# Second layer of a macaron block: the past tile's values projected in the gaps of the linear attention, and the order of the heads changed

## The chip, the cores and the metric

The kernel runs as one program on the 8 cores of one Trainium2 chip. Times are microseconds on the device, of the slowest core. A core has a matrix engine (TensorE: PE in the views, its weight loads PEld), VectorE (DVE), ScalarE (ACT), GpSimd (POOL) and SyncE (SP), which here issues the weight transfers. Each works through its own list of instructions in order; semaphores join them.

## The reference

x has 4 sequences of 256 tokens, 256 wide. `_L0_ffn_ref` is a whole transformer layer (RMS norm, causal attention of 16 heads of 128, then a mixture of 16 experts with 6 chosen and a shared one), applied twice with the same weights; between the two stands a linear attention (GLA).

```python
def _L0_attn_ref(x, W_qkv, W_out):                 # GLA
    q, k, v = np.split(x @ W_qkv.T, 3, -1)         # q = phi(q), k = phi(k), phi = elu + 1
    out = q * cumsum(k * v) / (q * cumsum(k) + EPS)
    return out @ W_out.T * HD ** (-0.5)

def _L0_ffn_ref(x, ...):
    h = rmsnorm(x, ln1_w)
    q, k, v = h @ wq, h @ wk, h @ wv               # 16 heads of 128
    attn = softmax(where(causal, q @ k.T / sqrt(HD), -1e9))
    x = x + (attn @ v) @ wo
    t = rmsnorm(x, ln2_w)
    probs = softmax(t @ gate_w.T)                  # top 6 of 16, renormalised
    hh = silu(t @ eg_w) * (t @ eu_w)
    return x + routed(hh @ ed_w) + shared(t)

x = x + 0.5 * _L0_ffn_ref(_layernorm(x), ...)
x = x + _L0_attn_ref(_layernorm(x), ...)
x = x + 0.5 * _L0_ffn_ref(_layernorm(x), ...)
```

## The kernel before

Two cores share a sequence. Each works on two tiles of 128 tokens: tile 0 is the past, tile 1 (`OWN`) is its own. The first layer (L = 0) and the GLA are done for both tiles; in the second layer (L = 1) only the own tile has queries, but keys and values of both are needed. Stages follow each other: attention 0, MoE 0 with the GLA of tile 0 woven into its last units, the GLA of tile 1 and the norms (a stretch where PE has little to do and is fed with idle matmuls, `keep_warm`), attention 1, MoE 1.

Precision: every operand is a pair, high part and rest, and each product is three passes (`product`, `product_beside`). So each result in PSUM is read twice: ACT copies the high part (`qk_high`, `v_high`, `probsT_high`, `context_high`), DVE subtracts to get the rest (`qk_low`, `v_low`, ...).

Weights come in pieces of 128x512 (MoE pieces up to 768 wide) in one fixed order, `ORDER`, made by `weight_schedule`. SP loads a piece into a staging buffer, as far ahead as `FREED_BY` lets it (some nine pieces). Then ACT (`round_weights`, placed at a step of its own list) or POOL (pieces in `POOL_ROUNDS`, L441) rounds the high part into a ring of eight slots, and POOL subtracts for the rest (`split`, L446), always POOL and always in `ORDER`, which then counts `weight_ready`. PE waits for that count (`weights`). In the attention there are per two heads two q/k pieces, one value piece and one output piece.

For L = 1 the first eight attention pieces are split at the end of MoE 0 (steps 14 to 17), and the others in the attention, piece "qk" j + 3 at step j. `wait_for_place` keeps a piece from a ring slot still in use.

PE's attention list (L1229 to L1258) is written by hand: per turn j transposes of the probabilities j - 1, scores j, q/k projection j + 1, context j - 1, a value projection (past or own tile, in turn), output projection j - 2. DVE's (L795 to L819) is: mask and minimum of the scores j, rest of the transposed probabilities j - 1, normalise j (which waits for ACT's exponential j), rest of queries and keys, of the context, of the values. ACT's stands at L548 to L570. Two value products of the past tile (pairs 0 and 1) are already done in the gap (L1413, L1416).

## Time and profile before

| | |
|---|---|
| three runs | 267.44, 267.9, 268.9 us, median 267.9 |
| profiled execution | 267.91 us |
| its span on the slowest core (core 6) | 266.1 us; the cores: 263.2 to 266.1 |
| busy shares | PE 95%, DVE 74%, POOL 64%, ACT 59% |
| transferred | 32.29 MB, mean 121 GB/s |

The span runs from the first to the last instruction of the core; the execution's time has a little more around it. Where a row gives a start and a duration, the distance between two starts on one engine tells what an instruction costs in a full engine; the duration is longer, as instructions overlap at their ends. Brackets at the end of a row give the idle time before it and what ended it. The stages, by the span: attention 0 until about 90, MoE 0 until 155, the gap until 174.4, attention 1 until 232, MoE 1 until the end.

### The profile page before, as it was taken

Reading aid. Unit: us, or ns where it says so; the run is one execution under the profiler, and the core shown is the slowest. Engines: PE = TensorE matmul, PEld = TensorE weight load, DVE = VectorE, ACT = ScalarE, POOL = GpSimd, SP = SyncE. Lnnn points to the kernel's source line nnn. Section 1 sums busy time; section 2 is a strip of 40 time slices with the busy share of each in tenths; the row PEclk is TensorE's granted clock in tenths of the full one; section 3 lists DMA queues with packets and bytes.
Section 4 is the critical chain, followed back from the end, with each engine's and each line's share of the span. In section 5 each row is a group of like instructions: output and inputs, shape, how many; then the busy total and the mean of one; then the engine's idle time right before and its main releaser. Section 6 shows DMA issues by size and latency. Waiting matters only on the chain.

```text
span 266.1 us, 5565 instructions; the slowest of 8 cores (263.2 to 266.1 us)
## 1 busy us (share of the span) xinstructions
PE 253.3 (95%) x1843; PEld 231.6 (87%) x1847; DVE 197.8 (74%) x704; ACT 157.9 (59%) x405; POOL 171.1 (64%) x142
## 2 busy tenths in 40 slices
PE   8699999999998989999999998989999999999995
PEld 2397999999997679999999984588999999599995
DVE  4558888787877599555488988668888888578553
ACT  1549868787855467665547724136677776265551
POOL 1637899999965079999415825021999996067550
PEclk9799999999999999999999999999999999999999
DMA  5954558676454136686522330000455435223000
GB/s 129 299 160 134 151 150 227 174 190 175 117 159 127 67 118 154 184 226 171 177 81 80 120 121 0 2 11 28 120 159 160 118 121 154 87 60 118 2 0 20
DMA packets 16011, 32.29 MB, mean 121 GB/s; under 512 B 1904, under 2 KB 2672, under 8 KB 15984
## 3 DMA queue, kind: packets, MB, share of 16 engines
q1 hardware_dynamic: 15264, 31.41, 41.0%
q10 hardware_dynamic: 720, 0.53, 0.7%
q8 instruction: 15, 0.25, 0.4%
q14 instruction: 12, 0.10, 0.1%
HBM read 31.80 MB, written 0.13 MB: 120 GB/s over the span
## 4 chain that ended last, share of the span: by engine, by line
PE 60%; DVE 24%; ACT 7%; DMA 3%; issue 2%; POOL 2%; ACTq 0%; DVEq 0%
PE bank L1078 40%; PE bank L1223 5%; ACT bank L530 4%; PE bank L1179 4%; DVE QK L740 3%; PE bank L1286 3%; DVE work L775 3%; DMA lnw<-ln_dram 3%; PE bank L1118 2%; PE bank L1190 2%; DVE bank L758 2%; DVE Vl L729 2%; DVE Cl L793 2%; PE bank L1095 2%; DVE work L856 2%
## 5 line engine op out<-in xcount | busy, mean ns | idle before, releaser
L446 POOL TENSOR_TENSOR ring_l<-raw,ring_h 128x512 fp32r<-128x512 f32 (+1 forms) x82 | 115.3, 1421 | 56.3 <-ACT ring_h L500 54.8
L500 ACT ACTIVATE ring_h<-raw 128x512 fp32r<-128x512 f32 (+1 forms) x67 | 45.2, 693 | 0.0
L1078 PE MATMUL bank<-ring_h,hT 128*128 128x256 f32 (+1 forms) x200 | 35.9, 301 | 0.0
L530 ACT ACTIVATE bank<-bank,nmax 128x256 f32<-128x256 f32 (+1 forms) x48 | 19.7, 410 | 25.7 <-DVE nmax L758 25.7
L849 DVE SCALAR_TENSOR_TENSOR work<-work,bank 128x192 f32<-128x192 f32 (+2 forms) x54 | 15.7, 332 | 20.3 <-ACT work L585 20.2
L446 POOL TENSOR_TENSOR kept_l<-raw,kept_h 128x768 fp32r<-128x768 f32 (+3 forms) x18 | 29.8, 1663 | 0.7
L1078 PEld LDWEIGHTS bank<-ring_h,hT 128*128 128x128 f32 x200 | 30.2, 189 | 0.0
L1078 PE MATMUL bank<-hT,ring_h 128*128 128x256 f32 x192 | 28.7, 286 | 0.0
L1078 PE MATMUL bank<-kept_h,hT 128*128 128x384 f32 (+3 forms) x144 | 28.2, 317 | 0.0
L1118 PE MATMUL bank<-zeros 128*128 128x512 bf16 x81 | 24.8, 436 | 1.4 <-DVE zeros L982 1.2
L1078 PEld LDWEIGHTS bank<-hT,ring_h 128*128 128x128 f32 x192 | 25.8, 195 | 0.0
L1179 PE MATMUL bank<-QK 128*128 128x128 f32 (+1 forms) x144 | 24.9, 298 | 0.2 <-DVE QK L748 0.2
L1078 PEld LDWEIGHTS bank<-kept_h,hT 128*128 128x128 f32 x144 | 23.5, 188 | 0.0
L740 DVE TENSOR_TENSOR QK<-bank,QK 128x512 fp32r<-128x512 f32 (+2 forms) x48 | 20.7, 460 | 3.3 <-ACT QK L521 3.3
L1078 PE MATMUL bank<-ring_l,hT 128*128 128x256 f32 (+1 forms) x100 | 22.3, 304 | 0.9 <-DVE Vl L729 0.9
L592 ACT ACTIVATE PT<-bank 128x384 fp32r<-128x384 f32 (+1 forms) x27 | 12.6, 466 | 16.9 <-PE bank L1286 16.8
L585 ACT ACTIVATE work<-bank,half_rstd 128x384 f32<-128x384 f32 (+2 forms) x27 | 14.8, 553 | 12.5 <-PE bank L1078 11.4
L441 POOL TENSOR_SCALAR ring_h<-raw 128x512 fp32r<-128x512 f32 x15 | 9.4, 626 | 17.4 <-PE bank L1078 11.2
L775 DVE TENSOR_SCALAR work<-bank,rinv 128x256 f32<-128x256 f32 (+1 forms) x48 | 19.6, 436 | 1.1
L521 ACT ACTIVATE QK<-bank 128x512 fp32r<-128x512 f32 (+1 forms) x32 | 17.4, 544 | 5.1 <-PE bank L1078 5.0
L1078 PE MATMUL bank<-hT,ring_l 128*128 128x256 f32 x96 | 19.9, 288 | 0.0
L758 DVE CUSTOM_DVE_ANT_0 bank<-bank,mask 128x256 f32<-128x256 f32 (+1 forms) x48 | 17.7, 396 | 2.7 <-PE bank L1179 2.6
(161 smaller groups left out, 614.6 us busy)
## 6 DMA issues: line engine op xcount, KB each, us to landing
raw<-att_dram SPq DMA_DIRECT2D x68, 256.0 KB, 3.1
raw<-gu_dram SPq DMA_DIRECT2D x18, 384.0 KB, 3.4
raw<-dn_dram SPq DMA_DIRECT2D x10, 384.0 KB, 3.3
raw<-gu_dram SPq DMA_DIRECT2D x4, 256.0 KB, 3.0
raw<-dn_dram SPq DMA_DIRECT2D x2, 256.0 KB, 3.5
raw<-gu_dram SPq DMA_DIRECT2D x1, 368.0 KB, 3.8
raw<-gu_dram SPq DMA_DIRECT2D x1, 352.0 KB, 6.0
mask<-mask_dram ACTq DMA_DIRECT2D x1, 192.0 KB, 7.7
```

What stands on the lines that cost most here:

```text
L446: nc.gpsimd.tensor_tensor(lo, raw_place(n), hi.bitcast(F32), ALU.subtract)\
L500: nc.scalar.activation(place(piece)[0], raw_place(n), ACT.Copy).then_inc(act_rounded, 1)
L521: nc.scalar.activation(QKh[:, 512 * (g % 2):512 * (g % 2) + qkn], qk_bank(g)[:, 0:qkn], ACT.Copy).then_inc(qk_hi, 1)
L530: last = nc.scalar.activation(score_bank(g)[:, a:b], score_bank(g)[:, a:b], ACT.Exp, bias=nmax[:, q:q + 1], scale=-1.0, accum_out=rsum[:, ...
L585: nc.scalar.activation(tanh_t[u % 2][:, 0:width(u)], gate_bank(u), ACT.Tanh, scale=half_rstd[:, t:t + 1])\
L740: return v.tensor_tensor(QKl[:, a + o:a + o + n], qk_bank(g)[:, o:o + n], QKh[:, a + o:a + o + n].bitcast(F32), ALU.subtract)
L758: return v.tensor_tensor_reduce(out=score_bank(g)[:, a:b], in0=score_bank(g)[:, a:b], in1=added[:, a:b], scale=-SCALE, scalar=3.0e38, op0= ...
L775: last = v.tensor_scalar(probs[g % 2][:, a:b], score_bank(g)[:, a:b], rinv[:, q:q + 1], None, ALU.mult)
L849: made = [wrote(v.scalar_tensor_tensor(tanh_t[u % 2][:, o], tanh_t[u % 2][:, o], 1.0, gate_bank(u)[:, o], ALU.add, ALU.mult)) for o in halves]
L1078: last = nc.tensor.matmul(o, a, b, start=start and n == 0, stop=stop and n == len(hi + lo) - 1, skip_group_check=not (start and stop))
L1118: nc.tensor.matmul(idle[:, :], zeros[:, 0:P], zeros[:, :], start=True, stop=True)
L1179: last = nc.tensor.matmul(score_bank(g)[:, a:a + keys], part(qk, P * m, P)[q], part(qk, qn, keys)[k], start=n == 0, stop=q == 1, skip_grou ...
```

## The change

The past tile's values of all eight pairs of heads are projected before or at the very start of attention 1: pair 0 between the GLA's transposes and its output product, pairs 1 to 4 after that product, pairs 5 and 6 after the transposes of the own tile, pair 7 inside the start of the attention. The value pieces for it are a new kind of piece, "past", loaded in MoE 0 in the steps where the first eight attention pieces were; they are loaded and split again later for the own tile. Three attention pieces are split by POOL in a new part, "gap", the rest in the attention, where POOL now rounds only every second output piece and ACT the others. The rest of a past value is made by a matmul with minus the identity in PSUM and a second copy by ACT, no longer by DVE. In the loop of layer 1 PE takes scores before transposes, projects queries and keys two heads ahead, and projects values only in even turns; DVE normalises head j - 1 at the start of turn j. Work buffers are laid out anew.

```diff
 START, POOL_START = 4, 2
+GAP_PIECES = 3
+PAST_V_BEFORE = 5
+PAST_V_AFTER = [0, 0, 0, 0, 1, 2, 5, 6]
...
-                where = ("moe", 0, 14 + n // 2) if n < RING else at[piece]
+                where = ("gap", 1, 0) if n < GAP_PIECES else at[piece]
             plan.setdefault(where, []).append(("att", L, *piece))
+    for p in range(PAIRS):
+        plan.setdefault(("moe", 0, 14 + p // 2), []).append(("past", p))
...
-               | {p for w in SCHEDULE if w[:2] == ("att", 1) for p in SCHEDULE[w] if p[2] in ("wv", "wo")})
+               | set(SCHEDULE["gap", 1, 0])
+               | {p for w in SCHEDULE if w[:2] == ("att", 1) for p in SCHEDULE[w] if p[2] == "wo" and p[3] % 2 == 0})
...
+        with nc.sbuf_tensor("past_pairs", [P, 2048], F32R) as past_pairs:
+            pass
+        moe_work = sb("moe_work", 2048)
...
+        minus = sb("minus", P, F32R)
...
+        past_v = [[past_pairs[:, 512 * n + 256 * k:512 * n + 256 * k + 256] for k in range(2)] for n in range(4)]
+        past_v += [[a[:, 256 * n:256 * n + 256] for a in (GKh, GKl)] for n in range(2)]
+        past_v += [[a[:, 512 * n:512 * n + 256] for a in (Vh, Vl)] for n in range(2)]
...
+        def past_v_bank(p): return bank[(5, 6, 0, 1, 5, 6, 5, 6)[p]][:, 0:256]
...
-            return ring_place(ATT_PIECES * L + ATT_ORDER.index((kind, n)))
+            return ring_place(ATT_ORDER.index((kind, n)))
...
-            early = {(0, 0): 0, (1, 0): 1, (0, 1): 2}
...
+            return v_made(L, p, OWN) + 1
...
+            elif piece[0] == "past":
+                eng.wait_ge(down_done, piece_units(0, ROLLED[-1]) + 1)
             elif piece[0] == "att":
-                r = ATT_PIECES * piece[1] + ATT_ORDER.index(piece[2:])
+                L, r = piece[1], ATT_ORDER.index(piece[2:])
                 if r < RING:
+                    after(eng, past_v_done, L * (r + 1))
                     return
-                if r < ATT_PIECES + RING and piece[1]:
-                    eng.wait_ge(down_done, piece_units(0, ROLLED[-1]) + 1)
-                    return
-                L, old = divmod(r - RING, ATT_PIECES)
-                kind, n = ATT_ORDER[old]
+                kind, n = ATT_ORDER[r - RING]
...
-            next_at = POSITION[SCHEDULE[min(w for w in SCHEDULE if w[:2] == ("att", 1))][0]]
+            next_at = POSITION[SCHEDULE["gap", 1, 0][0]]
...
+            def past_v_high(p):
+                act.wait_ge(past_v_done, p + 1)
+                nc.scalar.activation(past_v[p][0], past_v_bank(p), ACT.Copy).then_inc(past_v_hi, 1)
+
+            def past_v_low(p):
+                act.wait_ge(past_v_rest, p + 1)
+                nc.scalar.activation(past_v[p][1], past_v_bank(p), ACT.Copy).then_inc(past_v_ready, 1)
...
+                else:
+                    past_v_low(PAIRS - 2)
                 qk_high(1)
+                if L == 1:
+                    past_v_high(PAIRS - 1)
                 round_weights("att", L, -1)
                 exponentials(0)
                 v_high(L, 0, 1)
-                exponentials(1)
...
+                if L == 1:
+                    past_v_low(PAIRS - 1)
...
+                else:
+                    qk_high(2)
+                    round_weights("att", L, 0)
+                    for j in range(1, H + 1):
+                        probsT_high(j - 1)
+                        if j < H:
+                            exponentials(j)
+                        round_weights("att", L, j, slice(0, 1))
+                        if j + 2 < H:
+                            qk_high(j + 2)
+                        if j + 1 < H and (j + 1) % 2 == OWN:
+                            v_high(L, (j + 1) // 2, (j + 1) % 2)
                         context_high(j - 1)
...
+                        round_weights("att", L, j, slice(1, None))
...
-                    v_high(1, 0, 0)
+                    past_v_high(0)
+                    for p in range(1, PAST_V_BEFORE):
+                        past_v_high(p)
+                        past_v_low(p - 1)
                     hT_high(3, 1)
-                    v_high(1, 1, 0)
+                    for p in range(PAST_V_BEFORE, PAIRS - 1):
+                        past_v_high(p)
+                        past_v_low(p - 1)
...
+                else:
+                    v_low(L, 0, 1)
+                    for j in range(1, H + 1):
+                        normalise(j - 1)
+                        if j < H:
+                            masked_scores(j)
+                        if j >= 2:
+                            context_low(j - 2)
+                        if 3 <= j < H and j % 2 == OWN:
+                            v_low(L, j // 2, j % 2)
+                        probsT_low(j - 1)
+                        if j + 1 < H:
+                            qk_low(j + 1)
+                        if j in (2, 3) and j - 2 in QUERY_TILES[L]:
+                            residual(j - 2)
+                    context_low(H - 1)
...
-                    v_low(1, 0, 0)
                     hT_low(3, 1)
-                    v_low(1, 1, 0)
...
+            def project_past_v(p, rest=None):
+                w = weights("past", p)
+                product(past_v_bank(p), [(hT(c, 0, P), part(w, 256 * c, 256)) for c in range(DC)], stop=False,
+                        rest=rest).then_inc(past_v_done, 1)
+
+            def past_v_less_high(p):
+
+                pe.wait_ge(past_v_hi, p + 1)
+                nc.tensor.matmul(past_v_bank(p), minus[:, :], past_v[p][0], start=False, stop=True,
+                                 skip_group_check=True).then_inc(past_v_rest, 1)
...
+                    after(pe, past_v_ready, L * PAIRS)
                     after(pe, ctx_ready, g)
-                    def values(t): return part((Vh, Vl), 512 * (p % 2) + 256 * t + HD * (j % 2), HD)
+                    def values(t):
+                        if L == 1 and t != OWN:
+                            return part(past_v[p], HD * (j % 2), HD)
+                        return part((Vh, Vl), 512 * (p % 2) + 256 * t + HD * (j % 2), HD)
...
+                else:
+                    past_v_less_high(PAIRS - 2)
                 project_qk(1)
+                if L == 1:
+                    pe.wait_ge(past_v_ready, PAIRS - 2)
+                    project_past_v(PAIRS - 1)
                 scores(0)
+                after(pe, past_v_ready, L * (PAIRS - 1))
                 project_v(L, 0, 1)
-                scores(1)
-                project_qk(2)
-                transpose_probs(0)
+                if L == 1:
+                    past_v_less_high(PAIRS - 1)
...
+                else:
+                    project_qk(2)
+                    for j in range(1, H):
+                        scores(j)
+                        transpose_probs(j - 1)
+                        if j + 2 < H:
+                            project_qk(j + 2)
+                        if j >= 2:
+                            project_out(j - 2)
+                        if j + 1 < H and (j + 1) % 2 == OWN:
+                            project_v(L, (j + 1) // 2, (j + 1) % 2)
+                        context(j - 1)
...
+                    pe.wait_ge(minus_ready, 1)
                     gla_turn(1)
-                    keep_warm(2, bank[4])
+                    project_past_v(0, wait_hT_high(3, 0))
                     gla_output(1)
-                    project_v(1, 0, 0, wait_hT_high(3, 0))
-                    keep_warm(12, bank[1])
+                    for p in range(1, PAST_V_BEFORE):
+                        after(pe, past_v_ready, PAST_V_AFTER[p])
+                        project_past_v(p)
+                        past_v_less_high(p - 1)
+                    keep_warm(1, bank[2])
                     transpose_z(3, 1)
-                    project_v(1, 1, 0)
-                    keep_warm(1, bank[1])
+                    for p in range(PAST_V_BEFORE, PAIRS - 1):
+                        after(pe, past_v_ready, PAST_V_AFTER[p])
+                        project_past_v(p)
+                        past_v_less_high(p - 1)
```

## Rows read from the trace of the kernel before

**Rows 1.** Windows: width; busy PE, PEld, DVE, ACT, POOL; granted clock; DMA share; GB/s

```profile
152.00:174.40 22.40, 19.86 (x122) 13.41 (x123) 17.86 (x58) 6.64 (x20) 6.43 (x10) 1.00 0.14 47
...
180.30:228.40 48.10, 47.03 (x384) 45.56 (x386) 41.94 (x159) 33.08 (x96) 36.87 (x35) 1.00 0.44 127
```

**Rows 2.** Chain that ended last: start, duration, what; second attention

```profile
186.82 0.57 ACT bank L530 x2
...
226.98 0.57 ACT bank L530 x2
...
231.64 0.44 DVE Y L826
```

**Rows 3.** Timeline, PE in one head of the second attention: start, duration, what

```profile
202.60 0.61 PE L1179 MATMUL bank<-QK 128*128 128x256 f32 x3
...
203.04 0.34 PE L1089 MATMUL bank<-hT,ring_l 128*128 128x128 f32 x2
...
204.21 0.34 PE L1089 MATMUL bank<-PT,Vl 128*128 128x128 f32 x2
...
204.67 0.40 PE L1078 MATMUL bank<-ring_l,hT 128*128 128x256 f32 x2
...
205.39 0.28 PE L1223 MATMUL bank<-ring_l,Ch 128*128 128x256 f32 x1
...
205.75 0.38 PE L1190 MATMUL bank<-ident,work 128*128 128x128 f32 x2
```

**Rows 4.** The same timeline, DVE

```profile
204.52 0.17 DVE L770 RECIPROCAL rinv<-rsum 128x1 f32<-128x1 f32 x1 [0.35 <-ACT bank L530]
...
205.12 0.61 DVE L740 TENSOR_TENSOR QK<-bank,QK 128x128 fp32r<-128x128 f32 x2
...
206.37 0.42 DVE L729 TENSOR_TENSOR Vl<-bank,Vh 128x256 fp32r<-128x256 f32 x1
...
206.70 0.42 DVE L758 CUSTOM_DVE_ANT_0 bank<-bank,mask 128x256 f32<-128x256 f32 x1
...
207.04 0.42 DVE L783 TENSOR_TENSOR PT<-bank,PT 128x256 fp32r<-128x256 f32 x1
```

**Rows 5.** The same timeline, ACT

```profile
203.92 0.45 ACT L530 ACTIVATE bank<-bank,nmax 128x256 f32<-128x256 f32 x1 [0.66 <-DVE nmax L758]
...
204.41 0.49 ACT L521 ACTIVATE QK<-bank 128x384 fp32r<-128x384 f32 x1
...
204.88 0.28 ACT L545 ACTIVATE Ch<-bank 128x128 fp32r<-128x128 f32 x1
```

**Rows 6.** Timeline, ACT's first rounding in the loop, and POOL there and later

```profile
184.76 0.62 ACT L500 ACTIVATE ring_h<-raw 128x512 fp32r<-128x512 f32 x1
...
185.47 1.29 POOL L446 TENSOR_TENSOR ring_l<-raw,ring_h 128x512 fp32r<-128x512 f32 x1 [7.38 <-ACT ring_h L500]
...
203.71 0.62 POOL L441 TENSOR_SCALAR ring_h<-raw 128x512 fp32r<-128x512 f32 x1
...
204.42 2.63 POOL L446 TENSOR_TENSOR ring_l<-raw,ring_h 128x512 fp32r<-128x512 f32 x2
```

**Rows 7.** Timeline, PE and ACT in the gap ahead of the second attention

```profile
167.21 0.59 PE L1118 MATMUL bank<-zeros 128*128 128x512 bf16 x2
...
167.89 0.48 PE L1078 MATMUL bank<-Vl,Ch 128*128 128x256 f32 x2
...
169.40 2.76 PE L1118 MATMUL bank<-zeros 128*128 128x512 bf16 x12
169.59 0.38 ACT L513 ACTIVATE Vh<-bank 128x256 fp32r<-128x256 f32 x1 [1.85 <-PE bank L1078]
...
172.70 0.63 ACT L489 ACTIVATE hT<-bank,lnw 128x128 fp32r<-128x128 f32 x2 [2.73 <-PE bank L1132]
...
173.59 0.47 PE L1078 MATMUL bank<-ring_l,hT 128*128 128x256 f32 x2 [0.92 <-DVE Vl L729]
...
174.41 0.52 PE L1089 MATMUL bank<-hT,ring_l 128*128 128x128 f32 x2
```

More of the change, by code:

```diff
@@ L143, in weight_schedule @@
     return plan
-PARTS = ("start", 0), ("att", 0), ("moe", 0), ("att", 1), ("moe", 1)
+PARTS = ("start", 0), ("att", 0), ("moe", 0), ("gap", 1), ("att", 1), ("moe", 1)
 SCHEDULE = weight_schedule()
@@ L202, in program @@
         Ch, Cl = sb("Ch", 2 * S, F32R), sb("Cl", 2 * S, F32R)
-        work = sb("work", 3584)
-        probs = [work[:, 768 + 384 * s:768 + 384 * s + 384] for s in range(2)]
-        tanh_t = [work[:, 1536 + WIDEST * s:1536 + WIDEST * s + WIDEST] for s in range(2)]
-        hid_t = [work[:, 2304 + WIDEST * s:2304 + WIDEST * s + WIDEST] for s in range(2)]
-        g_kq, g_r = [work[:, 512 * t:512 * t + 512] for t in range(TILES)], work[:, 1024:1536]
-        g_kv, g_den = work[:, 3072:3328], work[:, 3328:3584]
+        with nc.sbuf_tensor("past_pairs", [P, 2048], F32R) as past_pairs:
+            pass
+        moe_work = sb("moe_work", 2048)
+        work = sb("work", 1536)
+        probs = [work[:, 256 + 384 * s:256 + 384 * s + 384] for s in range(2)]
+        tanh_t = [moe_work[:, 512 + WIDEST * s:512 + WIDEST * s + WIDEST] for s in range(2)]
+        hid_t = [moe_work[:, 1280 + WIDEST * s:1280 + WIDEST * s + WIDEST] for s in range(2)]
+        g_kq, g_r = [moe_work[:, 0:512], work[:, 0:512]], work[:, 512:1024]
+        g_kv, g_den = work[:, 1024:1280], work[:, 1280:1536]
         g_num = g_kv
@@ L284, in place @@
         def place(piece):
-            return {"att": att_place, "moe": moe_place, "gla": gla_place}[piece[0]](*piece[1:])
+            return {"att": att_place, "moe": moe_place, "gla": gla_place, "past": ring_place}[piece[0]](*piece[1:])
         def raw_place(n):
@@ L344, in v_made @@
         def v_made(L, p, t):
-            early = {(0, 0): 0, (1, 0): 1, (0, 1): 2}
-            return H * L + (early.get((p, t), 2 * p + t) if L else 2 * p + t)
+            return H + p if L else 2 * p + t
         def v_made_both(L, p):
-            return max(v_made(L, p, t) for t in range(TILES)) + 1
+            return v_made(L, p, OWN) + 1
         def rounded_before(n, by_pool):
@@ L420, in _ @@
                     source = att_in[ATT_ORDER.index(piece[2:])]
+                elif piece[0] == "past":
+                    source = att_in[ATT_ORDER.index(("wv", piece[1]))]
                 elif piece[0] == "gla":
@@ L508, in _ @@
             nc.scalar.activation(ss[:, 0:1], lnw[:, 0:1], ACT.Exp)
+            nc.scalar.activation(minus[:, :], ident[:, :], ACT.Copy, scale=-1.0).then_inc(minus_ready, 1)
             def v_high(L, p, t):
```

106 lines of the change are left out of this document (58 added, 48 removed).

## The prediction

> **What bounds the kernel now.** I read the stages first. In the second layer's attention loop PE is busy 47.03 of 48.10 us, DVE 41.94, ACT 33.08 and POOL 36.87; in the gap ahead of it (152 to 174.4) DVE 17.86 of 22.40 and PE 19.86, much of it idle matmuls (L1118); the granted clock is 1.00, that is 2.4 GHz, in both [rows 1]. Nothing but these two stages is changed in order, so the chain is read there: an exponential per head, head 3's at 186.82, head 15's at 226.98, which is 40.16 us for 12 heads: 3.29 us a head and one hiccup of 0.64. The sum for the residual follows the last exponential by 4.66 us (231.64) [rows 2].
>
> Why 3.29? One head on PE, by start times: scores, q/k projection 1.17, context 0.46 (0.42 of it its matmuls, the rest a wait), values 0.72, output 0.36, transposes 0.14 [rows 3]. With scores at 3 x 0.12 (three matmuls of the form that takes 0.36 in the output) this is 3.2: PE is nearly full. DVE is the other half. It goes normalise 0.60, queries/keys and context rests 1.25, values' rest 0.33, mask 0.34, then 0.42 for the probabilities' rest, and then waits for ACT's exponential of the same head, which could start only after that mask [rows 4, 5]. POOL takes 0.71 + 2 x 1.31 = 3.33 a head too, but it began the loop with slack: its first rest there started at 185.47 after 7.38 us idle, because eight pieces had been split before the loop [rows 6].
>
> **The change part by part.**
>
> The gap. The past tile's eight value products move out of the loop (two were already in the gap, six in the loop). Each is 6 matmuls of 0.12 = 0.72, plus one matmul with minus the identity, which no row shows; its form (128x128 stationary, 256 columns) is that of the output's, 0.12, and at the pace of a 512-column idle matmul, 0.23, it would be the dearest: for seven in the gap 0 to 0.8 more. The second copy of each product, by ACT from the same bank, I take as dear as the first, 0.38 (0.28, the context's copy of half the columns, to 0.49, the q/k copy of half as many again). PE: pair 0 replaces two idle matmuls and the old first value product, 167.21 + 0.72 = 167.93, where the GLA output began at about 167.9: no cost. Pairs 1 to 4 cost 4 x 0.84 = 3.4 from about 168.65, ending at 172.0 in place of twelve idle matmuls (2.76); with one idle matmul the transposes start at 172.2, as now. ACT has eight extra copies of 0.38 there and reaches the last hT copy (172.70 now) some 0.1 late. Behind it, pair 6 waits until pair 4's rest is copied: hT done 173.43, two copies of 0.38, 174.2, then 0.84, so the first q/k projection starts at 175.05 instead of 174.4 (174.6 counted without the idle matmul ahead of it) [rows 7]. Cost 0.5 to 0.6; between 0 (if pair 6's wait is hidden) and 1.0.
>
> The weights. Eight value pieces are loaded and split a second time. Their splits sit where eight attention pieces sat, so that stage is unchanged and SP's queue, POOL's statistics of the past tile behind them included, keeps its place. The staging area frees in the gap, when no DMA is pressing. What is lost is the head start: only three attention pieces are split in the gap (POOL, 2.0 each, done at about 174.1), and 29 instead of 24 are left. Each then needs ACT 0.62, a start 0.1 later, POOL 1.29 [rows 5, 6], all in ACT's order.
>
> The start of the loop, traced. First and second q/k projections with a minus matmul between them: issued until 177.5. Pair 7: 178.22, its end 0.16 later. ACT copies it (178.8), rounds q/k piece 2 (179.4), POOL's rest lands at 180.75. PE has scores 0, the own value product and the minus matmul until 179.42: it waits 1.3. Projection until 181.92, ends 182.08; ACT's copy 0.49, rounding of piece 3 until 183.2, POOL until 184.55; PE, with scores 1 and transposes 0, wants it at 182.42: it waits 2.1. Projection and context until 186.17. POOL splits the output piece with both its steps (2.0, until 186.5) before q/k piece 4, 187.85; PE wants that at 186.67: it waits 1.2. Projection, output, value, context: scores 3 start at 190.5. Before they start at 186.82 - 1.32 = 185.5 (scores 202.60, exponential 203.92 [rows 3, 5]). The loop begins 5.0 late; 1.1 of it is a q/k projection merely done earlier, repaid at the end.
>
> The loop. Without past values PE has 2.42 in an odd turn, 3.13 in an even one (0.36 + 0.14 + 1.17 + 0.36 + 0.42, and 0.72), 2.78 mean. DVE has 2.86 and 2.53; POOL 2.8, as only every fourth head has its 0.71; ACT about 2.6. By sums a head would take 2.8. But queries two ahead halve the lead of the weights: turn j+1 projects piece j+3, whose rounding stands behind exponential j. From the start of scores j: last matmul ends 0.52, DVE mask to exponential 0.51 (1.08; 1.33 where ACT still rounds the second piece), exponential 0.49, rounding 0.62, POOL 0.09 + 1.29: weight ready at 3.6 to 3.85. In an even turn PE still has 1.17 + 0.36 + 0.72 + 0.42 = 2.65 behind it. The pair takes 3.6 to 3.85 + 2.65 = 6.25 to 6.5; DVE's own ring gives the same: odd turn, mask 0.57 after scores, 0.34 + 1.25 + 0.33 + 0.34 + 0.60 to the normalised head, transposes 0.14, that is 3.6. I take 6.37 against 2 x 3.29 = 6.58. A lower bound is PE's sum 5.55, an upper one 6.7 (both rings with 0.2 more of ACT's queue).
>
> The normalisation a turn later does take away DVE's wait for the exponential of the same head; late next is the weight, then DVE's order. Half of the values' rests (0.33 each) also leave DVE's loop; ACT has them in the gap.
>
> The hiccup stays too: DVE's residual subtraction stands in turn 3 in both kernels (0.64 in the chain now [rows 2]). Behind it the transposes of turn 4 would end at 194.7 instead of 194.1, with the weight there at 194.25: 0.5.
>
> The sum: scores 13 at 190.5 + 5 x 6.37 + 0.5 = 222.85; turn 13 2.42, turn 14 (no projection, transposes wait for DVE until 1.2) 2.69: scores 15 at 227.95. Its exponential is 1.8 later (DVE and ACT behind): 229.75 against 226.98, +2.8. The tail of 4.66 and the MoE behind are the same. 266.1 + 2.8 = 268.9 span; the profiled execution took 267.91, 1.8 more than its span: 270.7; the median of the runs is 267.9, the same, so nothing is shifted.
>
> PE's clock. The rows show it at 1.00 where PE waited 0.92 [rows 1, 7]; no row has a wait of 2.1. The Trainium skill ("TensorE: Matmul & The Clock Gate", "HAM oscillation — how this bites in real kernels") warns that waits for data between short bursts throw the array back to half rate, which speaks against this start. By that rule the result is the rival below; by the rows the clock stays and nothing is added.
>
> **Rivals.**
> Faster: the weights are not late, because ACT and POOL run ahead of my tracing; the loop then goes by sums, about 2.9 a head, and the start has 1 us of waits instead of 4.6. Scores 3 at 186.9, 13 at 186.9 + 10 x 2.9 + 0.5 = 216.4, scores 15 at 221.5, last exponential 223.3: 3.7 less, 264.2. It decides from a weight lead under 2.8 after scores. For it: three engines below 2.9. Against: ACT's order puts the rounding behind the exponential.
> No change: start waits half my size (an ACT rounding that slips ahead while PE is late), the loop as forecast: 270.7 - 2.3 = 268.4.
> Slower still: the clock falls to 1.2 GHz in the start waits (11 us, three waits). Some 3 to 4 us of matmuls at twice their time and a loop that hides part: +2, 272.7.
> That the change doesn't do what it says: past products are plainly issued in the gap; I give it nothing.
>
> **How the numbers follow.** Forecast 0.52, faster 0.15, no change 0.21, clock 0.12. Gap 0 to 1.0, start waits 3 to 6, pair 6.15 to 6.5 make the likeliest one's own range 268.8 to 272.5. With the other cases 8 in 10 lie in 266.4 to 273.0. A difference under 0.5% (1.3 us) can't be told from none. Faster by more than that: 0.15 and a part of the no-change case, 0.18. Within: the rest of it and the low end of mine, 0.24. Slower: 0.58.
>
> **What would show it.** Right: PE idle ahead of three q/k projections at the start of the loop, ended by POOL's ring_l; POOL idle from about 174 to 179; exponentials 6.4 per pair, unequal turns; the last near 229.7. The projection of even turns waits for POOL or just after DVE's L775. Wrong: a loop under 6.1 per pair, or scores 3 before 188; a granted clock under 1.0 at 178 to 190; the gap's transposes later than 172.5.

## The result, and the profile after

The changed kernel takes 274.37 us (median of 6 runs, 272.92 to 291.34), the kernel before 267.73 (6 runs of the same comparison). The highest is an execution in which two cores of one die ran at a mean granted clock of 0.86 and 0.87 and took 17 us longer; such executions are left out of every ratio in this document, but not out of the medians. The ratio is 1.0207, 95% interval 1.0177 to 1.0237, which is 5.5 us of 267.73; the two medians are 6.6 apart. The forecast was 270.7, range 266.4 to 273.0: the sign was right, the size not, and the time lies outside the range. The profiled execution took 273.86 against 267.91, its slowest core 272.1 against 266.1, so 1.8 us lie around the span in both.

To separate stages I use one stretch that every core has: from the start of the first layer's sum of the residual (the first of its two tiles) to the start of the second layer's (VectorE, L826 before, L894 after; the second layer's is the instruction of [rows 2] at 231.64). Called "sum to sum" below, it holds MoE 0, the gap and the second attention. It is 141.9 to 142.1 us on all eight cores before, and 147.1 to 147.3 on seven of eight after: +5.2. Ahead of it nothing was changed, behind it are 34.4 to 34.5 us before and 34.4 to 34.7 after.

The 5.2 stand in four parts. Up to the second layer's first q/k projection (its first product of queries and keys) the changed kernel takes 0.9 more; from there to the scores of head 3 4.4 more (15.60 against 11.19); from scores 3 to scores 13 0.3 more; behind them 0.4 less. So the change costs nearly all of its time before the steady loop, and the loop itself gains nothing.

Busy time by engine in three stretches, kernel before (slowest core): first queries and keys to scores 3, scores 3 to scores 13, scores 13 to the end of the second layer's sum. Columns as in [rows 1].

```profile
174.41:185.60 11.19, 10.45 (x81) 9.51 (x80) 8.93 (x34) 6.07 (x18) 2.04 (x3) 1.00 0.08 23
185.60:219.07 33.47, 33.27 (x284) 33.08 (x282) 29.20 (x112) 24.36 (x71) 31.82 (x31) 1.00 0.48 135
219.07:232.08 13.01, 12.49 (x88) 10.26 (x87) 9.84 (x37) 5.97 (x19) 4.91 (x5) 1.00 0.39 123
```

The same view of the changed kernel (slowest core), the same three stretches.

```profile
175.98:191.58 15.60, 11.87 (x96) 11.20 (x95) 7.75 (x29) 9.87 (x27) 9.41 (x8) 1.00 0.38 103
191.58:225.32 33.74, 31.82 (x252) 29.75 (x251) 28.29 (x106) 26.03 (x74) 26.64 (x22) 1.00 0.54 150
225.32:237.97 12.65, 11.43 (x73) 8.74 (x72) 9.64 (x35) 5.86 (x19) 3.40 (x4) 1.00 0.23 69
```

The values' work did leave the loop, but PE's time did not follow: it is idle 3.73 us of the first stretch (0.74 before), 1.92 of the second (0.20 before) and 1.22 of the last (0.52 before), 6.9 in all against 1.5. So the removed work became waits, and in part longer products: over the three stretches PE is busy only 1.1 less (55.12 against 56.21), though five value products of 0.72 have left them for the gap. In the long turn below, for instance, the scores last 0.89 where in the short one they last 0.52. Where the waits stand at the start, in the timeline of the changed kernel (start, duration, what, in brackets the idle time ahead and what ended it):

```profile
174.61 0.38 ACT L538 ACTIVATE GK<-bank 128x256 fp32r<-128x256 f32 x1
175.04 0.51 PE L1144 MATMUL bank<-ring_l,hT 128*128 128x256 f32 x2 [0.63 <-ACT GK L538]
...
179.66 1.14 ACT L516 ACTIVATE ring_h<-raw 128x512 fp32r<-128x512 f32 x2
180.36 2.52 POOL L462 TENSOR_TENSOR ring_l<-raw,ring_h 128x512 fp32r<-128x512 f32 x2 [5.43 <-ACT ring_h L516]
181.68 0.44 PE L1155 MATMUL bank<-hT,ring_l 128*128 128x128 f32 x2 [1.15 <-POOL ring_l L462]
...
185.57 0.44 PE L1155 MATMUL bank<-hT,ring_l 128*128 128x128 f32 x2 [1.87 <-POOL ring_l L462]
...
188.77 0.44 PE L1155 MATMUL bank<-hT,ring_l 128*128 128x128 f32 x2 [0.71 <-POOL ring_l L462]
...
191.58 0.52 PE L1256 MATMUL bank<-QK 128*128 128x256 f32 x3
```

The first two rows are the wait of past pair 6 for ACT's second copy (0.63), the three POOL waits are those of the forecast, and POOL's 5.43 us of idleness stand ahead of the first of them, where before it had split pieces ahead [rows 6]. A pair of heads in the steady loop, changed kernel (turn j runs from scores j to scores j + 1), from the scores and mask of one odd turn to the next scores after the even turn:

```profile
205.68 0.52 PE L1256 MATMUL bank<-QK 128*128 128x256 f32 x3
206.23 0.43 DVE L809 CUSTOM_DVE_ANT_0 bank<-bank,mask 128x256 f32<-128x256 f32 x1 [0.93 <-PE bank L1256]
...
206.90 0.29 DVE L844 TENSOR_TENSOR Cl<-bank,Cl 128x128 fp32r<-128x128 f32 x1
207.11 0.41 DVE L780 TENSOR_TENSOR Vl<-bank,Vh 128x256 fp32r<-128x256 f32 x1
207.44 0.41 DVE L834 TENSOR_TENSOR PT<-bank,PT 128x256 fp32r<-128x256 f32 x1
207.77 0.61 DVE L791 TENSOR_TENSOR QK<-bank,QK 128x128 fp32r<-128x128 f32 x2
208.25 0.89 PE L1256 MATMUL bank<-QK 128*128 128x256 f32 x3
208.69 0.48 DVE L826 TENSOR_SCALAR work<-bank,rinv 128x256 f32<-128x256 f32 x1
209.23 0.44 PE L1267 MATMUL bank<-ident,work 128*128 128x128 f32 x2
209.42 0.42 PE L1155 MATMUL bank<-hT,ring_l 128*128 128x128 f32 x2
...
212.22 0.52 PE L1256 MATMUL bank<-QK 128*128 128x256 f32 x3
```

One turn is 2.57, the next 3.97: a pair takes 6.54 to 6.55 where before it took 6.58. In the long turn the transposes stand 3.55 behind the scores of the turn before (205.68 to 209.23), which are 0.55 from the scores to the mask, and then the mask, VectorE's row of rests and the normalisation; PE then has 2.99 of its own, without a wait. In the short one VectorE waits 0.93 for PE. The two engines take turns in being late.

### The profile page after: what moved, and what is told of

It is laid out like the page before. It is cut to its first block, busy times and chain, and to the rows that moved or that the text cites. A ratio compares the mean times of both kernels' runs of the same rounds, so it can differ in the third digit from the quotient of the medians.

```text
span 272.1 us, 5600 instructions; the slowest of 8 cores (269.1 to 272.1 us)
## 1 busy us (share of the span) xinstructions
PE 253.6 (93%) x1837; PEld 231.5 (85%) x1841; DVE 196.1 (72%) x696; ACT 166.8 (61%) x428; POOL 177.4 (65%) x144
## 4 chain that ended last, share of the span: by engine, by line
PE 68%; DVE 16%; ACT 4%; POOL 4%; issue 3%; DMA 3%; ACTq 0%; DVEq 0%; POOLq 0%
PE bank L1144 44%; PE bank L1304 5%; PE bank L1256 5%; PE bank L1388 3%; PE bank L1161 3%; DMA lnw<-ln_dram 3%; PE bank L1267 3%; POOL ring_l L462 2%; PE bank L1184 2%; DVE bank L809 2%; PE bank L1155 2%; DVE moe_work L924 1%; DVE work L826 1%; PE bank L1198 1%; DVE Cl L844 1%
## 5 line engine op out<-in xcount | busy, mean ns | idle before, releaser
L462 POOL TENSOR_TENSOR ring_l<-raw,ring_h 128x512 fp32r<-128x512 f32 (+1 forms) x90 | 125.2, 1408 | 63.2 <-ACT ring_h L516 62.0
L516 ACT ACTIVATE ring_h<-raw 128x512 fp32r<-128x512 f32 (+1 forms) x81 | 53.9, 682 | 0.0
L917 DVE SCALAR_TENSOR_TENSOR moe_work<-moe_work,bank 128x192 f32<-128x192 f32 (+2 forms) x54 | 15.7, 332 | 20.4 <-ACT moe_work L631 20.3
L1256 PE MATMUL bank<-QK 128*128 128x128 f32 (+1 forms) x144 | 24.8, 292 | 0.6
L1184 PE MATMUL bank<-zeros 128*128 128x512 bf16 x67 | 21.7, 452 | 1.4 <-DVE zeros L1050 1.2
L631 ACT ACTIVATE moe_work<-bank,half_rstd 128x384 f32<-128x384 f32 (+2 forms) x27 | 14.8, 553 | 12.5 <-PE bank L1144 11.2
L1256 PEld LDWEIGHTS bank<-QK 128*128 128x128 f32 x144 | 19.3, 190 | 1.9 <-DVE QK L799 1.9
L826 DVE TENSOR_SCALAR work<-bank,rinv 128x256 f32<-128x256 f32 (+1 forms) x48 | 19.6, 437 | 1.1
```

Of the source, the lines that this page charges most:

```text
L462: nc.gpsimd.tensor_tensor(lo, raw_place(n), hi.bitcast(F32), ALU.subtract)\
L516: nc.scalar.activation(place(piece)[0], raw_place(n), ACT.Copy).then_inc(act_rounded, 1)
L631: nc.scalar.activation(tanh_t[u % 2][:, 0:width(u)], gate_bank(u), ACT.Tanh, scale=half_rstd[:, t:t + 1])\
L826: last = v.tensor_scalar(probs[g % 2][:, a:b], score_bank(g)[:, a:b], rinv[:, q:q + 1], None, ALU.mult)
L917: made = [wrote(v.scalar_tensor_tensor(tanh_t[u % 2][:, o], tanh_t[u % 2][:, o], 1.0, gate_bank(u)[:, o], ALU.add, ALU.mult)) for o in halves]
L1184: nc.tensor.matmul(idle[:, :], zeros[:, 0:P], zeros[:, :], start=True, stop=True)
```

## The experiments

Each is the changed kernel with the edit shown, unless it says otherwise. For each stand the median and the ratio to the kernel before on the same chip, where there are several executions, and sum to sum, which is the sharper of the two, as cores at full clock agree in it within 0.2 us. "One execution" means that the time stands alone, without an interval; the argument then rests on sum to sum and on the trace. A pair is two turns.

**1. More weights fetched in the gap.** `-GAP_PIECES = 3` `+GAP_PIECES = 7`

> The changed kernel, with seven attention pieces instead of three split by POOL in the gap, nothing else. Theory (the head start of the weights was lost): the three waits of PE for POOL's ring_l at the start of the loop (1.14, 1.86 and 0.72 us on core 0 of the changed kernel) go or shrink to under 0.7 in sum; scores 3 start about 3 us earlier, the pairs of heads stay at 6.55 us, and the time falls by 2.5 to 3.7 us to about 271. Rival (the start is bound by ACT and DVE anyway, the waits only cover it): under 1 us gained. Rival (the clock or the extra transfers cost the time): nothing gained.

Measured: 270.43 us, ratio 1.0117 (1.0070 to 1.0164); sum to sum 144.0 to 144.1, which is 3.1 less; pairs of heads unchanged at 6.55. The start waits for the weights are confirmed with their price, 3.1 of the 4.4 that the start costs, and so is that they have nothing to do with the loop. One distance between scores at the start is still 4.15 us; PE waits 1.07 in it for VectorE's normalised head.

**2. The own values' rest at the end of the turn before.**

```diff
-                        if 3 <= j < H and j % 2 == OWN:
-                            v_low(L, j // 2, j % 2)
                         probsT_low(j - 1)
                         if j + 1 < H:
                             qk_low(j + 1)
+                        if 3 <= j + 1 < H and (j + 1) % 2 == OWN:
+                            v_low(L, (j + 1) // 2, (j + 1) % 2)
```

> The changed kernel, with DVE's rest of the own values at the end of the even turn (behind the q/k rest) instead of in the odd turn ahead of the probabilities' rest. Theory (two rings of equal length: DVE's odd turn, 3.56 us from scores to transposes, and ACT's exponential, rounding and POOL's rest of the next q/k piece, 3.70): DVE's ring gets 0.33 shorter, the weights hold, PE then waits for POOL's ring_l in even turns; a pair goes from 6.55 to 6.45 to 6.55. Rival (DVE's order alone holds the loop): 6.2 to 6.25, 2 us less in all. Rival (the weights alone): 6.55 unchanged.

Measured (one execution): 277.67 us, sum to sum 151.8 to 152.4, pair 7.29. Missed. The edit made a wait that I had not followed: VectorE now stands ahead of its next normalisation until the values' product has ended and ACT has copied it. Its timeline, one core:

```profile
203.90 0.42 DVE L780 TENSOR_TENSOR Vl<-bank,Vh 128x256 fp32r<-128x256 f32 x1 [1.37 <-ACT Vh L530]
...
204.44 0.48 DVE L826 TENSOR_SCALAR work<-bank,rinv 128x256 f32<-128x256 f32 x1
...
204.97 0.44 PE L1267 MATMUL bank<-ident,work 128*128 128x128 f32 x2 [0.71 <-DVE work L826]
```

**3. ACT's first rounding ahead of the exponential.** In ACT's loop, `round_weights("att", L, j, slice(0, 1))` moves from behind `exponentials(j)` to ahead of it.

> The changed kernel, with ACT's rounding of the next q/k piece ahead of the exponential instead of behind it, so that POOL's rest is ready about 0.5 earlier and the exponential 0.5 later. Theory of two equal rings: DVE's ring holds, since its normalisation comes later than the exponential by 1.4; a pair stays at 6.5 to 6.6. Rival (the weights alone hold the loop): 6.05 to 6.2, 2 to 3 us less in all.

Measured (one execution): 273.33 us, sum to sum 147.1 to 147.2 on five cores (147.7 to 147.9 on the three whose clock fell in the start waits, as told below), pair 6.55 as it was. The weights alone do not hold the changed kernel's pair.

**4. Edits 2 and 3 together.**

> Both of the two edits before. Theory of two equal rings: only together do they shorten the loop, a pair to 6.2 to 6.3, which over six pairs is 1.5 to 2 us: about 272.5. Rival (only one of them holds it): the same as that edit alone.

Measured: 276.10 us, ratio 1.0324 (1.0272 to 1.0375), sum to sum 149.8, pair 6.90. Missed for the reason of run 2; but against run 2 (7.29) the earlier rounding now gains 0.39 a pair, so in that order of VectorE's work the weights do bind.

**5. VectorE's rest of the own values left out** (from pair 1 on; ACT's copy is counted in its place, so the part of the values' product with the rests is not what it should be).

```diff
-                        if 3 <= j < H and j % 2 == OWN:
-                            v_low(L, j // 2, j % 2)
```

> Measurement: the changed kernel without DVE's rest of the own values from pair 1 on (0.33 us in each odd turn; the context then uses a stale rest, so this part of the result is left out). Theory of two rings of nearly equal length (DVE's 3.56 from scores to transposes, the weights' 3.66 to 3.7 from scores to the q/k projection, which is 0.2 behind the transposes): DVE's ring falls to 3.23, the weights take over, a pair goes from 6.55 to 6.45 to 6.5 and PE waits for POOL's ring_l. Rival (DVE's order alone): 6.22.

Measured (one execution): 274.11 us, sum to sum 146.0 to 146.2 on six cores, pairs 6.41 and 6.48 in alternation. Taking 0.33 from VectorE's row gives back 0.10 a pair: behind it PE waits 0.26 and 0.16, in turn, for POOL's weights. So two rings (closed chains of work, each of which sets a least time for a pair) lie within 0.15 of each other, as the forecast had them.

**6. Edits 5 and 3 together.**

> The same with ACT's rounding of the next q/k piece ahead of the exponential. Theory of two rings: now both are shorter, a pair takes 6.15 to 6.25. Rival (DVE's order alone): the same as without the earlier rounding. Rival (ACT's or PE's order is a third ring): stays above 6.4.

Measured (one execution): 271.58 us, sum to sum 145.7 to 145.8 on six cores, pairs 6.21 and 6.50 in alternation; the forecast for it, 6.15 to 6.25, holds in every second pair. In the pair of 6.50 PE waits 0.25 for the q/k weights:

```profile
204.05 3.86 POOL L462 TENSOR_TENSOR ring_l<-raw,ring_h 128x512 fp32r<-128x512 f32 x3
...
205.40 0.30 PEld L1155 LDWEIGHTS bank<-hT,ring_l 128*128 128x128 f32 x2 [0.25 <-POOL ring_l L462]
...
207.88 0.62 POOL L457 TENSOR_SCALAR ring_h<-raw 128x512 fp32r<-128x512 f32 x1
```

The weights that are late are those whose split starts at 204.05. ACT had rounded them by 203.52, but POOL was still splitting the output piece ahead of them, which it could start only at 202.80, after 1.10 of idleness, when ACT had rounded that too. The next output piece POOL rounds itself (L457, 207.88, behind the wait and not its cause); the q/k weights behind it are there in time, and that pair takes 6.21. So POOL's queue is part of the weights' ring, and the pair is long where the output piece waits for ACT.

**7. The past values in the gap, the loop in its old order.** The second layer's loops of PE, ACT and VectorE are those of the kernel before, less the past values. PE's:

```diff
-                        scores(j)
-                        transpose_probs(j - 1)
-                        if j + 2 < H:
-                            project_qk(j + 2)
+                    transpose_probs(j - 1)
+                    scores(j)
+                    if j + 1 < H:
+                        project_qk(j + 1)
```

> Half the change: past values in the gap, weights as in the changed kernel (three pieces in the gap), but the second layer's heads in the order of the kernel before (transposes, scores, q/k projection one ahead, normalisation in its own turn), value products in even turns only. Theory (the new order gains nothing by itself and doubles the start waits, since q/k piece 3 then stands behind the projection of piece 2): start waits of about 1.5 us in all, loop 3.1 to 3.15 a head (DVE's 3.29 less half of 0.33), from first to second residual sum 143 to 144 us against 142.0 before and 147.2 changed; time 269 to 270. Rival (the new order is the better part, the moved values the worse): 148 or more.

Measured: 269.49 us, ratio 1.0083 (1.0050 to 1.0116), sum to sum 143.3 to 143.5, pair 6.43. PE's longest wait for weights at the start is 0.79.

**8. Run 7 with seven pieces in the gap.** `-GAP_PIECES = 3` `+GAP_PIECES = 7`

> The same with seven attention pieces split in the gap. Theory: the rest of the start waits goes, 142 us or a little less from sum to sum, time 267 to 268, which is the kernel before within 0.5%. Rival (moved values pay once the weights are there): under 140.5, time below 266.5.

Measured: 268.42 us, ratio 1.0034 (1.0003 to 1.0065), sum to sum 142.5, pair 6.43. The head start of the weights is worth 0.8 there, not 3.1. Six products less in the loop gain 0.15 a pair and not 0.72, in all 0.6 from scores 3 on, and the gap takes more than that back (0.9).

**9. The own values' product ahead of the transposes.**

```diff
                         scores(j)
+                        if j + 1 < H and (j + 1) % 2 == OWN:
+                            project_v(L, (j + 1) // 2, (j + 1) % 2)
                         transpose_probs(j - 1)
```

(and the same lines out of their place ahead of `context(j - 1)`)

> The changed kernel, with the value product of the even turns ahead of the transposes instead of behind the output projection. Theory (in the even turn PE stands idle until DVE has normalised, at 3.56 us from the odd scores, and all its work behind that, 2.99 with the value product, closes the ring): 0.72 of work moves into that idle time, the transposes come 0.1 later, a pair falls from 6.55 to 5.9 to 6.0, the weights (3.7) stay just ahead; six pairs give 3.6 to 3.9 us of the 147.2 between the residual sums. Rival (the weights hold the loop by themselves): 6.4 or more. The start waits stay (3.7).

Measured (one execution): 273.25 us, sum to sum 145.2 to 145.3 on six cores, 1.9 less; turns 3.08 and 3.29, pair 6.37, where 5.9 to 6.0 was expected and 6.4 would have been the rival's. PE's 0.72 now covers VectorE's row, as meant, but only 0.18 of it arrives; 0.7 of the 1.9 is gained ahead of scores 3, where the third start wait goes. Another wait is late next, in its timeline:

```profile
198.74 0.39 ACT L564 ACTIVATE PT<-bank 128x256 fp32r<-128x256 f32 x1 [0.50 <-PE bank L1267]
...
201.52 0.30 PEld L1155 LDWEIGHTS bank<-hT,ring_l 128*128 128x128 f32 x2 [0.36 <-POOL ring_l L462]
```

**10. The new order alone.** The kernel before, with the second layer's loops in the new order and POOL rounding every second output piece, the past values still in the loop.

> The other half of the change: the second layer in the new order (scores first, queries two ahead, normalisation one turn later), but past values projected in the loop as before, eight pieces split ahead, POOL rounding only every second output piece. Theory (the order by itself neither gains nor loses much): DVE 2.86 and PE 3.14 in each turn, transposes at 3.56 less what PE hides, a head 3.2 to 3.3, 141.5 to 143 between the sums, within 0.5% of before. Rival (the new order is what costs, whatever the weights do): 144 or more. Rival (the new order is better where values are spread evenly): under 141.

Measured: 269.67 us, ratio 1.0071 (1.0048 to 1.0095), sum to sum 143.7, 3.30 a head. The order by itself gains nothing and loses 1.7, between what was expected and the rival: 0.9 ahead of scores 3, 0.5 in the one long turn of the loop (4.24 instead of 3.71), 0.3 at the end; its steady heads take 3.30, as before. Runs 7 and 10 cost 1.3 and 1.7, the change that has both 5.2: the 2.2 that are left over come from having both, and they stand at the start (4.4 there against 1.1 and 0.9).

**11. The residual at the front of VectorE's work.** `residual(OWN)` moves from turn 3 to ahead of `qk_low(0)` in the second layer.

> The changed kernel, with DVE's centred copy of the own tile (two instructions' worth, 0.6 us) ahead of the first q/k rest, where DVE is idle for 2.3 us, instead of in turn 3. Theory (the long turn 4, 4.96 against 3.97, is DVE's residual, in full): it becomes 3.97, 0.9 to 1.0 less in all. Rival (it is a weight that is late there): unchanged.

Measured (one execution): 273.80 us, sum to sum 146.2, 1.0 less; the turn of 4.96 becomes 3.97 like all others. The hiccup is VectorE's residual in full.

**12. Edits 1, 9 and 11 together.**

> The value product ahead of the transposes, seven pieces in the gap and the residual copy early, in one. Theory: the three terms add: 147.2 - 3.1 (start waits) - 3.7 (loop) - 0.9 = 139.5 between the sums, 2.5 less than before: 265 to 265.5, faster than both kernels. Rival (with a shorter loop POOL's rests, 2.8 a head, become late and hold it at 6.2 a pair): 141, 266.5 to 267.

Measured: 268.84 us, ratio 1.0028 (1.0003 to 1.0054), sum to sum 141.7, pair 6.37. Missed: 139.5 was expected, with a pair of 5.9 to 6.0. By that stretch it is 5.4 faster than the changed kernel and 0.3 faster than the kernel before; the time does not show the 0.3, and its profiled execution has cores at a lower clock behind the attention (last section).

**13. The kernel before with its residual at the front**, the edit of run 11.

> The kernel before, with one edit: in the second layer VectorE's residual moves from the turn of head 3 to the front of the attention's work, as in the eleventh run. In the trace of before one distance of scores is 3.71 us among ones of 3.29 to 3.40. Theory: there too the residual stands in full in VectorE's ring; that distance falls to about 3.3, residual sum to residual sum falls from 141.9-142.1 to 141.4-141.6 us, and the median to 0.998 of before (0.997 to 0.999). Rival: before's long distance is made by the start's late weights (3.62 and 3.47 us stand ahead of it) and not by the residual; then it stays and the time is within 0.1% of before, or the residual (about 1 us) delays the queries and keys of head 0 and the stretch grows by up to 1.

Measured: 267.81 us against 267.98, ratio 0.9980 (0.9956 to 1.0003), sum to sum 141.5 to 141.7 (141.9 to 142.1), and the distance of 3.71 is now 3.30. The mechanism is shown, 0.4 us; the time cannot be told from before.

**14. Edits 9 and 3 together.**

> The changed kernel with two edits: the own values' product ahead of the transposes (as in the ninth run, which made a pair of heads 6.37 us) and ScalarE's first rounding of a head's weights ahead of its exponential (as in the third, which left the changed kernel's pair at 6.55). Theory: in the ninth run the pair was held by the weights (TensorE waited 0.36 us at 201.52 for GpSimd's remainder of them), so rounding earlier now gains what it did on the second run's kernel, 0.3 to 0.4 us: pair 6.0 to 6.15, residual sum to residual sum 143.5 to 144.2 us (ninth run 145.3). Rival: it is VectorE's odd turn still, which waits 0.5 us for the turned weights behind the values' product; then the pair stays within 0.05 of 6.37 and the sum within 0.3 of 145.3.

Measured (one execution): 272.07 us, sum to sum 144.5 to 144.7 on seven cores, turns 2.70 and 3.53, pair 6.24. Between the two theories: the rounding gains 0.13 a pair where it gained nothing in run 3, so the weights were one of run 9's holds, but with them gone VectorE is late again. In its timeline the scores (L1256) last 0.78 instead of 0.52, as the weight load for their second matmul waits 0.20 for the queries' rest:

```profile
203.54 0.28 DVE L799 TENSOR_TENSOR QK<-bank,QK 128x128 fp32r<-128x128 f32 x1
203.60 0.78 PE L1256 MATMUL bank<-QK 128*128 128x256 f32 x3
...
203.87 0.30 PEld L1256 LDWEIGHTS bank<-QK 128*128 128x128 f32 x2 [0.20 <-DVE QK L799]
```

That VectorE's row holds these 6.24 us is read from the trace and was not tried by a further edit.

**15. Edits 1, 3, 9 and 11 together.**

> The twelfth run's kernel (values' product first, seven pieces of weights fetched in the gap, residual at the front) with ScalarE's first rounding ahead of the exponential. If the weights hold the ninth run's pair: pair 6.0 to 6.15 instead of 6.37, residual sum to residual sum 140.0 to 140.6 us (twelfth run 141.7, before 141.9 to 142.1), median 0.995 to 1.000 of before, as the slowest core's clock behind the attention takes some of it back as it did in the twelfth run. If VectorE holds it: 141.5 to 141.9 and 1.002 to 1.004 of before.

Measured: 267.74 us against 267.98, ratio 0.9986 (0.9966 to 1.0005), sum to sum 140.9 to 141.0. In this stretch it beats the kernel before by 1.0 to 1.2 us, on every core, and its fastest core takes 262.2 against 263.1 (medians over the executions of the ratio); the slowest core, which makes the time, 265.8 against 265.9. In 6 of 11 executions that slowest core had a mean granted clock of 0.972 to 0.979, in the kernel before, beside it, in 2 of 17. What brings this about was not tried; the gain of the stretch is shown, a gain of the time is not. No version measured here is faster than the kernel before by more than can be told.

## Why the prediction was wrong in size

The step of the prediction that failed is the loop: it was sized at 6.37 a pair of heads, from two rings of which the mean was taken, and 6.55 was measured. The hiccup, the end and the start were each too small as well, and the spread between the cores was no term at all.

Times of the changed kernel's slowest core are 0.6 us later than the forecast's from the start, as its first sum stands at 90.2 and that of the core in [rows 2] at 89.6; they are given here with that taken off.

- **What bounds the kernel.** Right: PE and VectorE both nearly full, and the loop set by their order, not by their sums. In the second stretch PE is 1.5 us less busy than before and VectorE 0.9 (31.82 and 28.29 against 33.27 and 29.20), and it is 33.74 long against 33.47, with 0.99 of it the hiccup (0.4 before).
- **The gap.** Right in kind. Past pair 6 waits 0.63 for ACT's second copy; the first q/k projection starts at 175.38 (175.05 forecast; 0.97 instead of 0.64 later than 174.41 [rows 7]). No run takes this part away, so its price is read from the trace.
- **The start waits.** Right in place, cause and nearly in size: 1.15, 1.87 and 0.71, in sum 3.7 against 4.6. PE came to each a little later and waited less; what counts is when the weights are there, 0.3 to 0.4 later than traced at each of the three. Scores 3: 191.0 against 190.5. Run 1 took 3.1 of it away; what is left of the start's 4.4, 1.3, has no run of its own.
- **The loop.** The step that failed most: 6.37 a pair, 6.55 measured, five times 0.18, so 0.9. I had two ends, 6.25 by VectorE's row and 6.25 to 6.5 by the weights, and took the middle; 6.55 is longer than either, and outside the 6.15 to 6.5 that I gave the pair. Measured are both rings (runs 5 and 6); in the changed kernel it is the VectorE one that binds, as PE waits for no weights in the loop and run 3 gains nothing, and that one was added up short. Scores to transposes is 3.55, where the 3.6 of the forecast had the 0.14 of the transposes in it: 0.09; the transposes are 0.19, the q/k projection 1.26 instead of 1.17, the context with its wait 0.46 instead of 0.42: another 0.18. The 0.46 stood in my own reading of the rows, and PE's five terms of a turn add up to 2.45 and not to 2.42. None is an instruction that I left out; each traced distance is a little longer than what I had added for it, and how much of that is the passing of work from one engine to the next was not tried. The value rest of 0.33 that leaves VectorE's row in each pair, and the early normalisation, are real, and worth 0.03 a pair.
- **The hiccup.** 4.96 against 3.97, so 0.99 and not 0.5. I had let the transposes of turn 4 wait beside the weights; run 11 shows that all of the residual (0.93) lies on the path, and run 13 that it costs 0.4 in the kernel before.
- **The end.** Turn 13 took 2.59 (2.42 forecast) and turn 14 3.33 (2.69): VectorE's row is as long there as ever, and PE has no projection to cover it. The last exponential starts 1.1 behind scores 15, not 1.8, at 231.7; the tail behind it is 5.2, not the 4.66 of [rows 2]: in the chain outputs 13, 14 and 15 all stand there (232.2, 234.4 and 236.5), each handed from ACT to VectorE to PE. Together 0.6 too little.
- **Up to here:** 0.5 + 0.9 + 0.5 + 0.6 = 2.5, added to the 2.8 of the forecast 5.3, which is the sum to sum of the slowest cores (147.3 against 142.0).
- **The slowest core.** What the time shows beyond these 5.3 (0.2 by the ratio, 1.3 by the medians) is no term of my sum at all. Over the executions of the ratio the fastest core is 5.5 us later than before (268.6 against 263.1), the slowest 6.4 (272.3 against 265.9, the kernel before as in run 15). The slowest cores had mean granted clocks of 0.981 to 0.994 in them, the fastest 1.00; what the clock does is read below, and that it makes the whole 0.9 is not shown.
- **The rivals.** "Faster" and "no change" fell: the loop was never near 2.9 a head, and the start waits were there. The clock rival is half right: the fall strikes some cores, for 0.5 to 1.3 us and not 2, and my rows did not tell how often. The granted clock under 1.0 at 178 to 190, which the forecast named as a sign of being wrong, stands on one core of eight, and that is not the slowest. The rival's 272.7 lies nearer to 274.37 than the forecast does, but in the profiled execution the slowest core had no such fall: that nearness is luck.

**The clock in the start waits.** All cores wait 1.14 to 1.15 and 1.86 to 1.87 us there. On seven of eight the granted clock stays at 1.00, 2.4 GHz. On core 2 it does not; its windows in the changed kernel:

```profile
180.00:184.00 4.00, 2.14 (x19) 1.90 (x18) 2.20 (x8) 2.38 (x7) 2.90 (x3) 1.00 0.44 134
184.00:186.00 2.00, 1.88 (x9) 1.47 (x9) 0.96 (x5) 1.67 (x5) 2.00 (x3) 0.50 0.46 141
186.00:188.00 2.00, 2.00 (x12) 2.00 (x13) 1.58 (x6) 0.94 (x4) 1.83 (x2) 0.65 0.66 205
188.00:190.00 2.00, 2.00 (x20) 2.00 (x19) 0.25 (x1) 1.33 (x4) 0.14 (x1) 1.00 0.49 144
```

0.50 is 1.2 GHz, behind the wait that ended at 182.34. Its sum to sum is 148.0 instead of 147.1 to 147.3. The runs make it a pattern: in the nine kernels whose start has the wait of 1.86 (after, and runs 2 to 6, 9, 11, 14) 16 of 72 cores fell there, for 0.5 to 1.3 us each; in the eight without it (before, and runs 1, 7, 8, 10, 12, 13, 15; longest wait there 1.08) none of 64. The Trainium skill ("TensorE: Matmul & The Clock Gate", "HAM oscillation — how this bites in real kernels") tells of a kernel in which waits for data between bursts of matmuls, longer waits than these, put the array back to half rate each time. Core 2's rows agree in kind, with a wait of 1.86; seven cores with the same waits do not show it. Which cores it takes stays open: no run here tells two cores with equal waits apart.

## What to carry to other kernels

Before work is moved ahead of a loop, ask what the loop's start had been living on: here it was the weights split ahead, and having three of them ready instead of seven cost 3.1 us (run 1). Where two engines hand work to each other in a ring, taking work off one of them can give back little: of 0.33 us 0.10 came back in run 5, and of six products of 0.72 the loop kept 0.15 a pair in run 8. Take the distances between starts from a trace rather than a sum of durations (the sum was 0.27 us a pair short here), and of two rings within 0.2 us of each other take the longer, not the mean. Before a wait is called cheap because one core shows it so, look at all cores: the time is the slowest's. And a small one-off on the fullest engine, here a residual subtraction of 0.9 us, may stand where that engine is idle: it gained 1.0 in run 11 and 0.4 in run 13.

## What the runs showed of the hardware

The spread of cores at the start goes with the clock too, in both kernels. Two windows of the slowest core of before and two of the changed kernel's, both in the first layer's start, where neither was changed (first the kernel before):

```profile
10.00:12.00 2.00, 2.00 (x8) 1.04 (x8) 1.23 (x7) 1.96 (x6) 0.79 (x2) 0.62 0.97 329
12.00:14.00 2.00, 2.00 (x10) 1.91 (x10) 1.75 (x13) 0.33 (x1) 2.00 (x2) 0.53 1.01 274
```

```profile
10.00:12.00 2.00, 1.75 (x7) 0.94 (x8) 0.57 (x2) 1.85 (x7) 1.02 (x1) 0.64 1.00 337
12.00:14.00 2.00, 2.00 (x8) 1.36 (x7) 2.00 (x15) 1.04 (x2) 1.41 (x2) 0.51 0.96 261
```

PE had waited 2.11 and 2.73 us there for its first tile; core 0 of before had waited 2.29 and core 7 of the changed kernel 2.92, and both stayed at 1.00. So the length of the wait alone does not decide here either. In these two executions six cores have such a fall; they reach their first sum at 88.6 to 90.2 us, the others at 86.8 to 87.7, and the slowest core is one of the six in both. In all 17 profiled executions together, 49 of 136 cores have such a fall; they reach their first sum at 88.5 to 91.2 us (median 89.2), the others at 86.6 to 88.6 (median 87.2).

A third level shows in some cores in MoE 1: a granted clock of 0.81, which is neither of the two levels, from 239 us on (run 11: from 246) to the end or nearly so. In run 12 on one core:

```profile
234.00:240.00 6.00, 6.00 (x40) 5.95 (x38) 5.25 (x23) 3.71 (x8) 5.16 (x4) 0.99 0.53 183
240.00:262.00 22.00, 22.00 (x143) 21.66 (x143) 12.81 (x42) 10.13 (x18) 10.61 (x6) 0.81 0.07 22
```

PE was busy without a gap ahead of it and in it on this core. The last stretch is then 36.8 to 37.1 us instead of 34.4. It was seen in the profiled executions of runs 11, 12 and 14, on cores 2 and 3, 0 to 3, and 6 and 7, and in each of the three one of them is the slowest core (in run 12 core 0, 267.7, where cores without it take 262.9 to 264.9). What sets it off was not tried.
